# Graph network: the edge stage's variance in mid-step, two values kept in PSUM, and the edges' end in five lots

## The chip, the cores and the metric

One NeuronCore of a Trainium2 chip runs the whole program in one launch. The metric is device time in microseconds (us). Engines are named as the profile names them: PE (TensorE), DVE (VectorE), ACT (ScalarE), POOL (GpSimd) and SP, which only issues DMAs here.

## What is computed

Four graph layers run one after the other over 3125 nodes with 64 features, each followed by a residual sum and a layer norm. The change touches layers two and three. Layer three (`L2_gnn`) works on 103125 edges (padded to 103424; `source` and `target` are `src` and `dst`, and the kernel walks the edges in the order of `dst`):

```
d = gelu(layer_norm(x @ Wd1 + bd1, g1, b1))          # x: 3 numbers of each edge
d = gelu(layer_norm(d @ Wd2 + bd2, g2, b2))
logits = (features @ W1)[target] - (features @ W2)[source] + d
e = exp(logits - segment_max(logits, target)[target])
a = e / segment_sum(e, target)[target]
out = segment_sum(a * ((features @ W3)[source] + d), target)
```

In layer two (`L1_gnn`) each weight is exp(leaky_relu(s_src[src] + s_dst[dst])); the kernel computes it densely over blocks of nodes.

## The kernel before, in words

`graph_net_kernel` calls the stages in order. A stage is one block in which every engine has its own program; engines meet at semaphores only, and each works off its list strictly in order. Inside a stage `then(...)` (class `Count`) raises a counter after an instruction and makes the next one on that engine wait for it.

**score_sums (lines 1615 to 1706).** 25 blocks of 128 nodes. ACT computes `relu` and `exp` in two column parts (`bend`, `exp`, lines 1656 and 1663), DVE multiplies by the edge counts, PE adds into seven PSUM banks (line 1140), POOL copies a block's values. ACT's loop runs twice the body per turn, and a table load stands at line 1663 in each turn.

**edge_softmax (lines 1812 to 2192).** The edges are cut into two halves of equal length; features of the first lie in partitions 0 to 63, those of the second in 64 to 127, and 101 steps of 512 columns walk both at once. Buffers are double, `s` is a step's parity, `c` its number. In step `c`:

- POOL gathers the rows `W2x, W3x` of 2 x 4 x 128 source nodes with eight indirect DMAs (line 1884), for step c+2 while step c runs; it needs the indices that DVE copies (line 2062) and the transposes of the last use of the buffer.
- PE (`step`, line 2023) does `turn_in(c)`: four transposes into the bank `w2p` (line 1976), four into `w3p` (line 1980); `turn_out(c-1)`: eight transposes of the two sums `s0`, `s1` into `rp` in two halves (line 2002), with `linear_b(c+2)` (line 2015, second linear layer) between them; `linear_a(c+3)` (line 2009); `turn_counts(c)` (line 1988), six or seven bfloat16 transposes that prepare a matrix for the last layer; and last `variance(c+2)` (line 2020), a 128x128 averaging matmul over the squares in `sq`. Matmuls in float32 show as two instructions each.
- DVE: `lg = dn - w2p` (line 2084), indices, `v3 = dn + w3p` (line 2087), the scan of the running maximum `mx` (line 2092), `dec = lg - mx`, the two clamps (lines 2099, 2101), `ev = e * v3` (line 2104), the scan `s0` of the denominators (line 2107), `norm(c+1)` (line 2068), the scan `s1` of the numerators (line 2112).
- ACT: two copies of `rp` to `rows` (line 2155), the exps of `e` and `dec` (lines 2146, 2148), the copy of the counts (line 2164), Ln and Exp of the variance of c+1 (lines 2131, 2133), the square of c+2 (line 2127), a table load and the gelu of c+1 (line 2137, writes `dn`), the gelu of c+3 (line 2122), a table load (line 2141).
- SP loads attributes, segment starts and counts, and stores `rows`, `lg`, `mx` and the transposed counts.

The scans carry the value across steps and restart where a new target begins. What ends up at a target's last edge is its numerator and denominator.

**end_edges (lines 2195 to 2331).** From the degrees it derives the last edge of each of the 25 x 128 targets (DVE on 25 columns; two small matmuls), gathers the 25 x 128 rows of sums (POOL, line 2315), and after the fifth gather two single values per partition, the maxima at one target's end (line 2320). One target can straddle the two halves of the edges; its sums in the first half (`mid`) and in the second are rescaled with exps of the maxima's difference. `stra` is 1 at that target alone, `has` is 1 where a target has edges. Before the change all targets go through the rescaling: `a` and `b_` are factors on 128 x 25 x 64, `m` the reciprocal of the denominator. Then comes `x = x + result` and the layer norm (`layernorm_stats`, lines 539 to 546, ACT's root, reciprocal, product). Wide operations are 1600 elements per partition. The next stage, `sage_values`, begins when this one has ended.

## Time and profile before

| what | value |
|---|---|
| three runs | 2754.14, 2741.14, 2754.15 us, median 2754.14 us |
| the profiled execution | 2751.1 us, of which the span 2749.2 us |
| mean granted clock of PE over the span | 0.793 of full speed |
| busy share of the span | PE 64%, DVE 71%, ACT 60%, POOL 34% |
| PE busy from 1111.0 to 1245.8 us (score_sums) | 134.67 of 134.80 us |
| loop of edge_softmax, first to last step's `lg` | 1328.02 to 2415.57 us |
| end_edges, DVE's first to last instruction | 2442.16 to 2524.10 us |

A clock of 0.793 is a mean over stretches at full (2.4 GHz) and at half speed (1.2 GHz). The shares of busy time are means over stages of unlike kinds, so the stretches in the last three lines are what the change is measured against.

### The profile page before, as it was taken

What the parts mean: (1) busy time and instruction counts of PE and PEld (TensorE: products, weight loads), DVE (VectorE), ACT (ScalarE), POOL (GpSimd) and SP (SyncE); (2) the same over time, 40 slices, a digit from 0 to 9 for tenths busy, and PEclk for the clock granted to TensorE, in tenths of its full rate; (3) what the DMA queues carried; (4) which work ended last, traced back from release to release, by engine and by line L of the source; (5) the groups of instructions that cost most, each with busy time, mean ns of one, the idle gap of its engine ahead of it and who ended that gap; (6) DMA issues with size and microseconds to landing.
All of it is one profiled execution on the core that took longest, in us unless ns stands there. A gap on an engine that the chain in (4) does not pass through costs nothing. (4 is left out here: it accounts for less than half of the span.)

```text
span 2749.2 us, 36088 instructions
## 1 busy us (share of the span) xinstructions
PE 1770.5 (64%) x7293; PEld 1037.3 (38%) x7307; DVE 1960.8 (71%) x3397; ACT 1657.0 (60%) x2267; POOL 944.8 (34%) x935
## 2 busy tenths in 40 slices
PE   2466666379986773994666666676666666620846
PEld 1144444344442221333334443443344434410846
DVE  4598988479987995782577777777777777757244
ACT  0067787434546781992687888878787878830010
POOL 1010101000000000120777777777777777750000
PEclk8688878569998996996687777778777777755868
DMA  3034544238779990880566666666666666631625
GB/s 94 25 140 164 178 165 173 86 122 273 268 234 381 426 386 1 302 294 8 156 198 189 205 192 205 196 190 198 191 202 187 191 190 205 194 94 68 242 90 221
DMA packets 349406, 517.27 MB, mean 188 GB/s; under 512 B 42339, under 2 KB 280755, under 8 KB 342891
## 3 DMA queue, kind: packets, MB, share of 16 engines
q1 hardware_dynamic: 315434, 421.04, 44.2%
q0 software_dynamic: 26720, 54.65, 8.1%
q10 hardware_dynamic: 7200, 40.96, 3.9%
q8 instruction: 24, 0.39, 0.1%
q14 instruction: 28, 0.22, 0.0%
HBM read 282.58 MB, written 236.39 MB: 189 GB/s over the span
## 5 line engine op out<-in xcount | busy, mean ns | idle before, releaser
L1884 POOL DMA_INDIRECT es_got<-w,es_idx x808 | 844.7, 1045 | 340.4 <-issue 332.5
L2020 PE MATMUL en_pv<-en_sq,avg 128*128 128x512 f32 x202 | 183.1, 1004 | 348.7 <-ACT en_sq L2127 348.7
L1483 PE MATMUL acc<-src_hot,dst_hot 128*128 128x401 f16 x1008 | 229.3, 394 | 128.2 <-DVE src_hot L1455 89.7
L1645 POOL COPY ss_val<-val 128x65 f32 (+1 forms) x25 | 25.2, 1009 | 704.6 <-POOLq L1574 599.0
L1455 DVE TENSOR_SCALAR src_hot<-iota,col_key 128x400 f16<-128x400 f16 x1008 | 248.1, 320 | 0.0
L1483 PEld LDWEIGHTS acc<-src_hot,dst_hot 128*128 128x128 f16 x1008 | 149.1, 150 | 208.4 <-issue 188.1
L2155 ACT COPY es_rows<-es_rp 128x512 f32<-128x512 f32 x202 | 118.4, 586 | 151.2 <-PE es_rp L2002 149.1
L2084 DVE TENSOR_TENSOR es_lg<-es_dn,es_w2p 128x512 f32<-128x512 f32 x101 | 69.4, 687 | 189.0 <-PE es_w2p L1976 185.9
L1126 PE MATMUL ns_acc<-ns_ring,val 128*65 128x512 f32 (+1 forms) x350 | 146.4, 561 | 57.4 <-DVE ns_ring L1108 57.4
L2020 PEld LDWEIGHTS en_pv<-en_sq,avg 128*128 128x128 f32 x202 | 41.2, 255 | 368.4 <-issue 356.6
L2002 PE MATMUL es_rp<-ident,es_s 128*128 128x128 f32 x808 | 162.3, 337 | 6.8 <-DVE es_s L2112 4.6
L2002 PEld LDWEIGHTS es_rp<-ident,es_s 128*128 128x128 f32 x808 | 131.8, 182 | 80.5 <-ACT es_rows L2155 62.6
L868 PE MATMUL pd_dn<-hT 66*128 66x512 f32 (+1 forms) x350 | 151.8, 588 | 9.1 <-DVE pd_self_least L1006 5.0
L1512 ACT COPY cbuf<-acc 128x401 f32<-128x401 f32 x200 | 98.5, 492 | 92.0 <-PE acc L1483 45.8
L1551 POOL COPY deg_part<-cbuf 128x4 f32 x50 | 33.4, 668 | 332.7 <-ACT cbuf L1512 332.7
L1140 PE MATMUL ss_acc<-ss_w,ss_val 128*65 128x512 f32 (+1 forms) x350 | 134.6, 547 | 0.1
L2015 PE MATMUL en_pb<-en_d,blk 128*128 128x512 f32 x202 | 131.9, 741 | 0.9 <-ACT en_d L2122 0.9
L1976 PEld LDWEIGHTS es_w2p<-ident,es_got 128*128 128x128 f32 x404 | 86.9, 226 | 119.5 <-issue 111.1
L2141 ACT ACT_TABLE_LOAD x102 | 130.9, 1283 | 1.8
L2137 ACT ACT_TABLE_LOAD x101 | 129.6, 1283 | 1.8
L2107 DVE TENSOR_TENSOR_SCAN es_s<-es_dec,es_s,es_e 128x512 f32<-128x512 f32 x101 | 129.7, 1284 | 0.0
L2092 DVE TENSOR_TENSOR_SCAN es_mx<-es_lg,es_mx,es_pen 128x512 f32<-128x512 f32 x101 | 128.8, 1275 | 0.0
(497 smaller groups left out, 4178.7 us busy)
## 6 DMA issues: line engine op xcount, KB each, us to landing
rows<-es_rows SPq DMA_DIRECT2D x202, 256.0 KB, 2.7
...
ns_cnt<-counts_part SPq DMA_DIRECT2D x25, 1600.0 KB, 10.6
...
lg_plane<-es_lg SPq DMA_DIRECT2D x101, 256.0 KB
top_plane<-es_mx SPq DMA_DIRECT2D x101, 256.0 KB
...
```

Source lines behind the costliest of these rows:

```text
L868: nc.tensor.matmul(dn[:, i, 0:w], k["hT"][0:W66, 1, n * P:(n + 1) * P], k["hT"][0:W66, 0, a:a + w], start=True, stop=True).then_inc(prods, 1)
L1126: last = nc.tensor.matmul(acc[0:W65, i, 0:w], k["val"][:, n, 0:W65], ring[:, n % 4, a:a + w], start=False, stop=False, skip_group_check=True)
L1140: last = nc.tensor.matmul(acc[0:W65, i, 0:w], val[:, s, :], w_[:, s, a:a + w], start=False, stop=False, skip_group_check=True)
L1455: TS(src_hot[:, s, i, 0:PART].unsqueeze(1), k["iota16"][:, 0:PART].unsqueeze(1), k["col_key"][:, bass.ds(BATCH * b + i, 1)], None, ALU.is_ ...
L1483: last = nc.tensor.matmul(flat[:, bass.ds(places[i], PART + 1)], dst_hot[:, s, :, i], src_hot[:, s, i, 0:PART + 1], start=False, stop=Fals ...
L1884: pool.indirect_dma_start(got[:, s, t, half * 2 * F:(half + 1) * 2 * F], None, d["w23"], bass.IndirectOffsetOnAxis(ap=idx[:, s, half, t:t ...
L2002: last = nc.tensor.transpose(to[:, i, :, :], x[:, s, t * P:(t + 1) * P], k["ident"][:, :])
L2015: nc.tensor.matmul(pb[:, s, :], blk2[:, :], d1[:, :], start=True, stop=True).then_inc(lin_b, 1)
L2020: nc.tensor.matmul(pv[:, :], avg[:, :], sq[:, :], start=True, stop=True).then_inc(var, 1)
L2107: nc.vector.tensor_tensor_scan(s0[:, s, :], dec[:, s, :], e[:, s, :], s0[:, o, BANK - 1:BANK], ALU.mult, ALU.add).then_inc(s0_ready, 1)
L2137: nc.scalar.activation(dn[:, s, :], dn[:, s, :], ACT.Gelu, scale=pc[:, 2:3], bias=pc[:, 3:4])\
L2141: nc.scalar.preload_act_table_set("natural_log_exp_and_others")
```

## The change

It does five things:

- in `score_sums` ACT loads its table once ahead of the loop by an explicit instruction;
- in `edge_softmax` PE runs `variance(c + 1)` after `turn_out`, then `turn_counts(c)`, then `linear_a(c + 3)`, where `linear_a`, `turn_counts`, `variance(c + 2)` stood;
- `v3` and `ev` are written in place into the PSUM bank `w3p`, and the scan of `s1` reads them there; the transposes into `w3p` wait for that scan of the step before (`s1_ready`);
- `end_edges` gathers the last row of the straddling target as a third single gather (`own`), picks its column of `w1` with a product and 25 accumulating matmuls, and corrects that target alone on 64 elements; all other targets take the plain quotient (`alone = has - stra`);
- the gathers count on five semaphores, and the quotient, the sum and the layer norm run in five lots of 6, 6, 6, 4 and 3 columns, each when its gathers have landed; the norm's squares are made on ACT, and a lot's last product waits for the next lot's centring.

Declarations in `end_edges` are left out of the diff.

```diff
@@ -1662,6 +1662,7 @@
         act.sem_inc(waited, 1)
         nc.scalar.activation(z[:, s, cs], z[:, s, cs], ACT.Exp, scale=0.8,
                              bias=k["sdst"][:, 1, bass.ds(2 * h + s, 1)]).then_inc(exped[s][c], 1)
+    nc.scalar.preload_act_table_set("exp_and_others")
     bend(0, 0)
     with act.Fori(0, NBK // 2) as h:
         for s in range(2):
@@ -1819,11 +1820,9 @@
         dn = sb("es_dn", [P, 2, BANK])
         pen = sb("es_pen", [P, 2, BANK], BF16)
         lg = sb("es_lg", [P, 2, BANK])
-        v3 = sb("es_v3", [P, 2, BANK])
         mx = sb("es_mx", [P, 2, BANK + 1])
         dec = sb("es_dec", [P, 2, BANK])
         e = sb("es_e", [P, 2, BANK])
-        ev = sb("es_ev", [P, 2, BANK])
         s0 = sb("es_s0", [P, 2, BANK])
         s1 = sb("es_s1", [P, 2, BANK])
         rows = sb("es_rows", [P, 2, CT, 2, ROW])
@@ -1975,7 +1974,7 @@
         for t in range(CT):
             last = nc.tensor.transpose(w2p[:, t * P:(t + 1) * P], got[:, s, t, 0:4 * F:2], k["ident"][:, :])
         last.then_inc(turned2, 1)
-        pe.wait_ge(v3_ready, c)
+        pe.wait_ge(s1_ready, c)
         for t in range(CT):
             last = nc.tensor.transpose(w3p[:, t * P:(t + 1) * P], got[:, s, t, 1:4 * F:2], k["ident"][:, :])
         last.then_inc(turned3[s], 1)
@@ -2030,19 +2029,17 @@
             next_b()
         else:
             turn_out(h + s - 1, 1 - s, next_b)
+        if left >= 1:
+            variance(c + 1)
+            turn_counts(h, s)
         if left >= 3:
             linear_a(h + 1 + s, 1 - s)
-        if left >= 1:
-            turn_counts(h, s)
-        if left >= 2:
-            variance(c + 2)
     linear_a(0, 0)
     linear_b(0, 0, None)
     linear_a(0, 1)
     variance(0)
     linear_b(1, 1, None)
     linear_a(1, 0)
-    variance(1)
     pe.wait_ge(id_made, 1)
     steps(pe, step)
     turn_out(NCH // 2, 0, lambda: None)
@@ -2084,7 +2081,7 @@
         nc.vector.tensor_tensor(lg[:, s, :], dn[:, s, :], w2p[:, :], ALU.subtract).then_inc(lg_ready, 1)
         indices(h + 1, s)
         dve.wait_ge(turned3[s], h + 1)
-        nc.vector.tensor_tensor(v3[:, s, :], dn[:, s, :], w3p[:, :], ALU.add).then_inc(v3_ready, 1)
+        nc.vector.tensor_tensor(w3p[:, :], dn[:, s, :], w3p[:, :], ALU.add).then_inc(v3_ready, 1)
         dve.wait_ge(pen_loaded[s], 32 * h + 32)
         nc.vector.tensor_copy(mx[:, s, 0:1], mx[:, o, BANK:BANK + 1]).then_inc(carry, 1)
@@ -2101,7 +2098,7 @@
         nc.vector.tensor_scalar(dec[:, s, :], dec[:, s, :], 0.0, None, ALU.max).then_inc(dec_in, 1)
         dve.wait_ge(e_ready, c + 1)
         dve.wait_ge(v3_ready, c + 1)
-        nc.vector.tensor_tensor(ev[:, s, :], e[:, s, :], v3[:, s, :], ALU.mult).then_inc(ev_ready, 1)
+        nc.vector.tensor_tensor(w3p[:, :], e[:, s, :], w3p[:, :], ALU.mult).then_inc(ev_ready, 1)
         dve.wait_ge(dec_ready, c + 1)
         dve.wait_ge(rows_turned, 2 * c)
         nc.vector.tensor_tensor_scan(s0[:, s, :], dec[:, s, :], e[:, s, :], s0[:, o, BANK - 1:BANK],
@@ -2109,7 +2106,7 @@
         if left >= 1:
             norm(c + 1, o)
         dve.wait_ge(ev_ready, c + 1)
-        nc.vector.tensor_tensor_scan(s1[:, s, :], dec[:, s, :], ev[:, s, :], s1[:, o, BANK - 1:BANK],
+        nc.vector.tensor_tensor_scan(s1[:, s, :], dec[:, s, :], w3p[:, :], s1[:, o, BANK - 1:BANK],
                                      ALU.mult, ALU.add).then_inc(s1_ready, 1)
         dve.wait_ge(s0_ready, c + 1)
         dve.wait_ge(s1_ready, c + 1)
@@ -2192,33 +2189,39 @@
+LOTS = ((0, 6), (6, 12), (12, 18), (18, 22), (22, NBK))
...
@@ -2251,49 +2254,69 @@
     then(TT(stra, stra, t2, ALU.mult))
     then(TT(stra, stra, has, ALU.mult))
     then(TT(t2, stra, last_, ALU.mult))
-    then(V.tensor_reduce(there[:, :], t2, AX.X, ALU.add), "there")
+    then(V.tensor_reduce(there[:, 0:1], t2, AX.X, ALU.add), "there")
+    then(TT(alone, has, stra, ALU.subtract))
     dve.wait_ge(iotad, 1)
     then(V.tensor_copy(plane[:, :], planei[:, :]))
     dve.wait_ge(summed, 1)
-    then(TS(there[:, :], pp[:, 2, 0:1], -MID, 0.0, ALU.add, ALU.max))
-    then(TT(plane[:, :], plane[:, :], there[:, :], ALU.add))
-    then(V.tensor_copy(spot[:, :], plane[:, :]), "spot")
+    then(V.tensor_copy(spot[:, 1:2], pp[:, 2, 0:1]))
+    then(TS(there[:, 1:2], pp[:, 2, 0:1], -MID, 0.0, ALU.add, ALU.max))
+    then(TT(plane[:, :], plane[:, :], there[:, 1:2], ALU.add))
+    then(V.tensor_copy(spot[:, 0:1], plane[:, :]), "spot")
+    then(TT(a[:, :, :], w1[:, :, :], spread(stra), ALU.mult), "picks")
     dve.wait_ge(loaded, 48)
-    dve.wait_ge(top_got, 32)
+    dve.wait_ge(top_got, 48)
     then(TT(tops[:, :], tops[:, :], lasts[:, :], ALU.max))
     then(TS(diag[:, 0, :], k["ident"][:, F:2 * F], tops[:, 0:1], None, ALU.mult))
     then(TS(diag[:, 1, :], k["ident"][:, 0:F], tops[:, 2:3], None, ALU.mult), "diag")
+    dve.wait_ge(picked, 1)
+    then(V.tensor_copy(w1s, pp[:, 4, 0:F]))
     dve.wait_ge(spread_tops, 1)
     then(V.tensor_copy(both[:, :, :].rearrange("p a f -> p (a f)"), pp[:, 3, 0:2 * F]))
-    m1, m2 = (both[:, i, :].unsqueeze(1).to_broadcast([P, NBK, F]) for i in range(2))
-
-    then(TT(l2[:, :, :], w1[:, :, :], m2, ALU.add))
-    then(TT(a[:, :, :], w1[:, :, :], m1, ALU.add))
-    then(TT(l2[:, :, :], l2[:, :, :], a[:, :, :], ALU.subtract))
-    then(TS(a[:, :, :], l2[:, :, :], 0.0, -1.0, ALU.max, ALU.mult))
-    then(TS(b_[:, :, :], l2[:, :, :], 0.0, None, ALU.min))
-    then(TT(a[:, :, :], a[:, :, :], spread(stra), ALU.mult), "shifts")
-    dve.wait_ge(gathered, 16 * NBK)
-    s0, s1 = (r[:, :, i * F:(i + 1) * F] for i in range(2))
-    z0, z1 = (mid[:, i * F:(i + 1) * F].unsqueeze(1).to_broadcast([P, NBK, F]) for i in range(2))
-    dve.wait_ge(asem, 2)
-    then(TT(b_[:, :, :], b_[:, :, :], spread(stra), ALU.mult))
-
-    then(TT(m[:, :, :], s0, a[:, :, :], ALU.mult))
-    then(TT(l2[:, :, :], b_[:, :, :], z0, ALU.mult))
-    then(TT(m[:, :, :], m[:, :, :], l2[:, :, :], ALU.add))
-    then(V.reciprocal(m[:, :, :], m[:, :, :]))
-    then(TT(m[:, :, :], m[:, :, :], spread(has), ALU.mult))
-
-    then(TT(a[:, :, :], a[:, :, :], s1, ALU.mult))
-    then(TT(b_[:, :, :], b_[:, :, :], z1, ALU.mult))
-    then(TT(a[:, :, :], a[:, :, :], b_[:, :, :], ALU.add))
-    then(TT(a[:, :, :], a[:, :, :], m[:, :, :], ALU.mult))
+
+    then(TT(l2, w1s, both[:, 1, :], ALU.add))
+    then(TT(sh, w1s, both[:, 0, :], ALU.add))
+    then(TT(l2, l2, sh, ALU.subtract))
+    then(TS(fac[:, 0, :], l2, 0.0, -1.0, ALU.max, ALU.mult))
+    then(TS(fac[:, 1, :], l2, 0.0, None, ALU.min), "shifts")
+    dve.wait_ge(asem, 1)
+    then(TT(den, own[:, 0:F], fac[:, 0, :], ALU.mult))
+    then(TT(ex, mid[:, 0:F], fac[:, 1, :], ALU.mult))
+    then(TT(den, den, ex, ALU.add))
+    then(V.reciprocal(den, den))
+    then(TT(num, own[:, F:2 * F], fac[:, 0, :], ALU.mult))
+    then(TT(ex, mid[:, F:2 * F], fac[:, 1, :], ALU.mult))
+    then(TT(num, num, ex, ALU.add))
+    then(TT(num, num, den, ALU.mult))
+    then(TT(a[:, :, :], spread(stra), num.unsqueeze(1).to_broadcast([P, NBK, F]), ALU.mult))
     then(TT(x[:, :, :], x[:, :, :], a[:, :, :], ALU.add))
-    layernorm_stats(nc, then, x[:, :, :], a, t1, t2, "var")
-    dve.wait_ge(asem, 3)
-    then(V.reciprocal(t1, nr))
-    then(TT(x[:, :, :], x[:, :, :], spread(t1), ALU.mult))
+
+    def wide(col_, lo, hi):
+        return col_[:, lo:hi].unsqueeze(2).to_broadcast([P, hi - lo, F])
+
+    def normed(g):
+        lo, hi = LOTS[g]
+        dve.wait_ge(rooted, g + 1)
+        then(V.reciprocal(t1[:, lo:hi], nr[:, lo:hi]))
+        then(TT(x[:, lo:hi, :], x[:, lo:hi, :], wide(t1, lo, hi), ALU.mult))
+
+    for g, (lo, hi) in enumerate(LOTS):
+        s0, s1 = (r[:, lo:hi, i * F:(i + 1) * F] for i in range(2))
+        xs, as_ = x[:, lo:hi, :], a[:, lo:hi, :]
+        dve.wait_ge(gathered[g], 16 * (hi - lo))
+        then(V.reciprocal(as_, s0))
+        then(TT(as_, as_, wide(alone, lo, hi), ALU.mult))
+        then(TT(as_, as_, s1, ALU.mult))
+        then(TT(xs, xs, as_, ALU.add))
+        then(V.tensor_reduce(mean[:, lo:hi], xs, AX.X, ALU.add))
+        then(TS(mean[:, lo:hi], mean[:, lo:hi], 1 / F, None, ALU.mult))
+        then(TT(xs, xs, wide(mean, lo, hi), ALU.subtract), f"centred{g}")
+        if g >= 1:
+            normed(g - 1)
+        dve.wait_ge(squared, g + 1)
+        then(V.tensor_reduce(var[:, lo:hi], as_, AX.X, ALU.add))
+        then(TS(var[:, lo:hi], var[:, lo:hi], 1 / F, LN_EPS, ALU.mult, ALU.add), f"var{g}")
+    normed(len(LOTS) - 1)
 @block.tensor
 def _(pe):
@@ -2302,7 +2325,11 @@
     nc.tensor.matmul(pp[:, 0, 0:NBK], k["upper"][:, :], deg[:, :], start=True, stop=True)
     nc.tensor.matmul(pp[:, 1, 0:NBK], k["ones"][:, :], deg[:, :], start=True, stop=True).then_inc(prods, 1)
     pe.wait_ge(dsem, at_["there"])
-    nc.tensor.matmul(pp[:, 2, 0:1], k["ones"][:, :], there[:, :], start=True, stop=True).then_inc(summed, 1)
+    nc.tensor.matmul(pp[:, 2, 0:1], k["ones"][:, :], there[:, 0:1], start=True, stop=True).then_inc(summed, 1)
+    pe.wait_ge(dsem, at_["picks"])
+    for b in range(NBK):
+        last = nc.tensor.matmul(pp[:, 4, 0:F], k["ones"][:, :], a[:, b, :], start=b == 0, stop=b == NBK - 1)
+    last.then_inc(picked, 1)
     pe.wait_ge(dsem, at_["diag"])
     nc.tensor.matmul(pp[:, 3, 0:2 * F], k["ones"][:, :], diag[:, :, :].rearrange("p a f -> p (a f)"),
                      start=True, stop=True).then_inc(spread_tops, 1)
@@ -2313,22 +2340,26 @@
     pool.wait_ge(dsem, steps["dve"]["idx"])
     for b in range(NBK):
         pool.indirect_dma_start(r[:, b, :], None, d["rows"],
-                                bass.IndirectOffsetOnAxis(ap=idx[:, b:b + 1], axis=0)).then_inc(gathered, 16)
+                                bass.IndirectOffsetOnAxis(ap=idx[:, b:b + 1], axis=0)).then_inc(gathered[lot[b]], 16)
         if b == 4:
             pool.wait_ge(dsem, steps["dve"]["spot"])
             for got_, plane_ in ((tops, "top_plane"), (lasts, "lg_plane")):
                 pool.indirect_dma_start(got_[:, 0:1], None,
                                         d[plane_].rearrange("p (e o) -> (p e) o", o=1),
                                         bass.IndirectOffsetOnAxis(ap=spot[:, 0:1], axis=0)).then_inc(top_got, 16)
+            pool.indirect_dma_start(own[:, :], None, d["rows"],
+                                    bass.IndirectOffsetOnAxis(ap=spot[:, 1:2], axis=0)).then_inc(top_got, 16)
 @block.scalar
 def _(act):
     at_ = steps["dve"]
     act.wait_ge(dsem, at_["shifts"])
-    nc.scalar.activation(a[:, :, :], a[:, :, :], ACT.Exp).then_inc(asem, 1)
-    nc.scalar.activation(b_[:, :, :], b_[:, :, :], ACT.Exp).then_inc(asem, 1)
-    act.wait_ge(dsem, at_["var"])
-    nc.scalar.sqrt(nr, t2).then_inc(asem, 1)
+    nc.scalar.activation(fac[:, :, :], fac[:, :, :], ACT.Exp).then_inc(asem, 1)
+    for g, (lo, hi) in enumerate(LOTS):
+        act.wait_ge(dsem, at_[f"centred{g}"])
+        nc.scalar.activation(a[:, lo:hi, :], x[:, lo:hi, :], ACT.Square).then_inc(squared, 1)
+        act.wait_ge(dsem, at_[f"var{g}"])
+        nc.scalar.sqrt(nr[:, lo:hi], var[:, lo:hi]).then_inc(rooted, 1)
 HID = 2 * F
```

PE in the loop of the edge stage, one step from `turn_in` on (`es_w2p`, `es_w3p`: `turn_in`; `es_rp`: `turn_out`; `en_pb`: `linear_b`; `en_pa`: `linear_a`; `es_cp`: `turn_counts`; `en_pv`: `variance`). Before, with the rows of register and semaphore work left out:

```order
L1976 MATMUL es_w2p<-ident,es_got 128x128 x4
L1980 MATMUL es_w3p<-ident,es_got 128x128 x4
...
L2002 MATMUL es_rp<-ident,es_s 128x2x64 x4
...
L2015 MATMUL en_pb<-en_d,blk 128x512
...
L2002 MATMUL es_rp<-ident,es_s 128x2x64 x4
...
L2009 MATMUL en_pa<-en_attr,blk 128x512
...
L1988 MATMUL es_cp<-es_id,es_cin 128x128 x7
...
L2020 MATMUL en_pv<-en_sq,avg 128x512
```

The same piece of the changed kernel:

```order
L1975 MATMUL es_w2p<-ident,es_got 128x128 x4
L1979 MATMUL es_w3p<-ident,es_got 128x128 x4
...
L2001 MATMUL es_rp<-ident,es_s 128x2x64 x4
...
L2014 MATMUL en_pb<-en_d,blk 128x512
...
L2001 MATMUL es_rp<-ident,es_s 128x2x64 x4
...
L2019 MATMUL en_pv<-en_sq,avg 128x512
...
L1987 MATMUL es_cp<-es_id,es_cin 128x128 x7
...
L2008 MATMUL en_pa<-en_attr,blk 128x512
```

The variance matmul moved from the end of the step, right ahead of the next step's `w2p` transposes, to the place behind the second half of `turn_out`, and works on the set of the step before; the transposes of the counts and `linear_a` now come behind it.

DVE in `end_edges` of the changed kernel, from the straddling target's correction to the end of the first lot (`ee_r`: gathered rows; `ee_a`: result; `ee_one`: the one row's values; `ee_col`: 25-column values):

```order
L2291 TENSOR_TENSOR ee_a<-ee_col,ee_one 128x1600
L2292 TENSOR_TENSOR x<-x,ee_a 128x1600
L2307 RECIPROCAL ee_a<-ee_r 128x384
L2308 TENSOR_TENSOR ee_a<-ee_a,ee_col 128x384
L2309 TENSOR_TENSOR ee_a<-ee_a,ee_r 128x384
L2310 TENSOR_TENSOR x<-x,ee_a 128x384
L2311 TENSOR_REDUCE ee_col<-x 128x6
L2312 TENSOR_SCALAR ee_col<-ee_col 128x6
L2313 TENSOR_TENSOR x<-x,ee_col 128x384
L2317 TENSOR_REDUCE ee_col<-ee_a 128x6
L2318 TENSOR_SCALAR ee_col<-ee_col 128x6
```

Two operations stay 1600 wide ahead of the lots; the reciprocal, the products and the norm, which were 1600 wide, are now 384 wide (256 and 192 in the last two lots) and come once per lot.

## Rows read from the trace of the kernel before

**Rows 1.** The page's first line: the span of the profiled execution.
```profile
span 2749.2 us, 36088 instructions
```

**Rows 2.** Waits, 1340 to 2400 us: engine line <- releaser: us, times, longest.
```profile
PE en_pv L2020 <- ACT en_sq L2127: 340.3, 97, 4.3
...
DVE es_lg L2084 <- PE es_w2p L1976: 172.9, 93, 4.5
```

**Rows 3.** Timeline of DVE: start, us, engine, line, operation [idle before <- releaser].
```profile
1328.02 0.69 DVE L2084 TENSOR_TENSOR es_lg<-es_dn,es_w2p 128x512 f32<-128x512 f32 x1 [4.40 <-PE es_w2p L1976]
...
1664.63 0.69 DVE L2084 TENSOR_TENSOR es_lg<-es_dn,es_w2p 128x512 f32<-128x512 f32 x1 [0.99 <-ACT es_dn L2137]
...
1675.77 0.69 DVE L2084 TENSOR_TENSOR es_lg<-es_dn,es_w2p 128x512 f32<-128x512 f32 x1 [1.99 <-PE es_w2p L1976]
...
2415.57 0.69 DVE L2084 TENSOR_TENSOR es_lg<-es_dn,es_w2p 128x512 f32<-128x512 f32 x1 [1.88 <-PE es_w2p L1976]
```

**Rows 4.** Timeline of PE, one step and the variance before it.
```profile
1662.37 1.12 PE L2020 MATMUL en_pv<-en_sq,avg 128*128 128x512 f32 x2 [3.27 <-ACT en_sq L2127]
...
1665.83 1.50 PE L2015 MATMUL en_pb<-en_d,blk 128*128 128x512 f32 x2
...
1667.17 0.60 PE L2002 MATMUL es_rp<-ident,es_s 128*128 128x128 f32 x4
...
1668.76 0.56 PE L1988 MATMUL es_cp<-es_id,es_cin 128*128 128x128 bf16 x7
...
1672.51 2.07 PE L2020 MATMUL en_pv<-en_sq,avg 128*128 128x512 f32 x2 [3.19 <-ACT en_sq L2127]
```

**Rows 5.** Timeline of ScalarE (ACT) in the same step.
```profile
1669.67 0.89 ACT L2164 COPY es_cout<-es_cp 128x896 bf16<-128x896 bf16 x1
...
1671.71 0.67 ACT L2127 ACTIVATE en_sq<-en_pb,pc 128x512 f32<-128x512 f32 x1
...
1673.69 0.81 ACT L2137 ACTIVATE es_dn<-es_dn,pc 128x512 f32<-128x512 f32 x1
```

**Rows 6.** Timeline of DVE: norm, second scan, next step's scan of the maximum.
```profile
1671.84 0.75 DVE L2068 SCALAR_TENSOR_TENSOR es_dn<-en_pb,pc,en_rs 128x512 f32<-128x512 f32 x1 [0.66 <-ACT en_rs L2133]
...
1672.50 1.28 DVE L2112 TENSOR_TENSOR_SCAN es_s<-es_dec,es_s,es_ev 128x512 f32<-128x512 f32 x1
...
1677.18 1.27 DVE L2092 TENSOR_TENSOR_SCAN es_mx<-es_lg,es_mx,es_pen 128x512 f32<-128x512 f32 x1
```

**Rows 7.** POOL's gathers: their group in 1340 to 2400 us, then its timeline.
```profile
L1884 POOL DMA_INDIRECT es_got<-w,es_idx x772 | 808.1, 1047 | 252.5 <-issue 244.6 <-DVE es_idx L2062 7.9
...
1619.90 0.94 POOL L1884 DMA_INDIRECT es_got<-w,es_idx  x1 [2.84 <-issue]
...
1677.35 1.86 POOL L1884 DMA_INDIRECT es_got<-w,es_idx  x1 [0.31 <-issue]
```

**Rows 8.** Timeline of end_edges, DVE and POOL.
```profile
2455.55 0.16 DVE L2263 TENSOR_TENSOR ee_tops<-ee_tops,ee_lasts 128x3 f32<-128x3 f32 x1 [8.75 <-DMA ee_lasts<-lg_plane,ee_spot]
...
2457.57 1.83 DVE L2270 TENSOR_TENSOR ee_l<-w1x,ee_both 128x1600 f32<-128x1600 f32 x1
...
2458.23 1.99 POOL L2315 DMA_INDIRECT ee_r<-rows,ee_idx  x1 [0.30 <-issue]
...
2484.97 1.83 DVE L2280 TENSOR_TENSOR ee_b<-ee_b,ee_col 128x1600 f32<-128x1600 f32 x1 [17.93 <-DMA ee_r<-rows,ee_idx]
...
2492.41 10.15 DVE L2285 RECIPROCAL ee_m<-ee_m 128x1600 f32<-128x1600 f32 x1
...
2522.28 1.82 DVE L2296 TENSOR_TENSOR x<-x,ee_col 128x1600 f32<-128x1600 f32 x1
```

**Rows 9.** Group of DVE's operations on 64 elements: xcount, busy us, mean ns.
```profile
L2469 DVE TENSOR_TENSOR agg<-agg,n_acc 128x64 f32 x100 | 22.1, 221 | 3.7 <-DVE agg L2466 0.3
```

**Rows 10.** score_sums: busy us of PE, PEld, DVE, ACT, POOL; PEclk; table loads.
```profile
1111.00:1245.80 134.80, 134.67 (x352) 46.76 (x352) 111.31 (x73) 122.70 (x84) 24.37 (x23) 1.00 0.82 288
...
L1663 ACT ACT_TABLE_LOAD x12 | 15.4, 1283 | 0.4 <-ACT ss_z L1656 0.2
```

25 lines of the change are left out of this document (14 added, 11 removed).

## The prediction

> **What bounds the kernel now.** The page first: the span is 2749.2 us [rows 1]. The execution that was profiled took 2751.1 us, 1.9 us of it around the span, and the median of the three runs is 2754.14, 3 us more. The change touches three stretches, so I read each by itself.
>
> The *edge loop* is 101 steps. DVE's subtraction `lg` opens each step; it starts at 1328.02 in step 0 and at 2415.57 in step 99 [rows 3], so a step lasts 10.985 us. The list of waits over 1340 to 2400 us [rows 2] shows `lg` waiting 172.9 us for PE's transposes into `w2p`, and PE's variance matmul waiting 340.3 us for ScalarE's square. The reader is to see one serial chain. ScalarE's square ends, at 1672.38 say, PE then runs the variance pair (2.07 us), then the `w2p` transposes [rows 4, 5], and only then can `lg` start, though the gelu that it also needs ended at 1674.50 [rows 5], 1.27 us before `lg` at 1675.77. One step earlier the variance pair took 1.12 us [rows 4], and `lg` (1664.63) came after 10.0 us. Steps with the short pair lie near 10.0 to 10.4 us, steps with the long one near 11.1. So the variance matmul, and how fast PE is clocked at its turn, sets the step.
>
> Right behind stands POOL. Its eight gathers a step take 0.95 us each with 0.30 between them, 10.0 us. In the list of groups they average 808.1/772 = 1.047 us busy and 0.327 idle [rows 7], 10.99 us for eight: POOL never rests, and the time left over lies *inside* gathers. The one at 1677.35 lasted 1.86 us, beside the scan of the running maximum [rows 6], which reads two SBUF tensors. This recurs at the same place of most steps. In 7 of the 101 steps it also stands still for 2.84 us within a group [rows 7].
>
> *end_edges* (2442 to 2524 us): DVE waits 17.93 us for the last of 25 gathers, then does a serial list of operations on all 1600 elements: 1.83 us each, and 10.15 us for the reciprocal [rows 8].
>
> *score_sums*: PE is busy 134.67 of 134.80 us at full clock [rows 10].
>
> **The change, part by part.**
> *Table preloaded in score_sums.* It takes 12 loads of 1.283 us, 15.4 us, off ScalarE [rows 10]. PE covers them, so the gain is 0. If PE's cover were gone it could be up to 15; I keep 1 for the range.
>
> *Variance in mid-step.* The variance of set c+1, whose square was made in the step before, now runs after the second half of `turn_out`, and the counts' transposes and `linear_a` after it. The pair leaves the chain square to `lg`. What is late next is ScalarE: from `lg` at 1664.63 its work runs to the end of the gelu at 1674.50, and `lg` can follow 0.03 us later, a step of 9.90 us. Two things are queued behind the moved matmul. First the counts' transposes: in the rows the second `turn_out` half starts 2.54 us after `lg` and takes 0.60 [rows 4]; ScalarE's table load now ends some 0.25 us later against `lg`, so the variance starts near 3.4 and with 1.12 us and 0.56 us of transposes ends near 5.0, just as ScalarE wants them (1669.67, 5.04 after `lg`, [rows 5]). Second, `linear_b` took 1.50 us where part of it was slow against about 1.07; when it is slow, 0.4 us goes into the step. SP waits for `linear_a` and for the counts' transposes only to load data of a later step: 0. That is 9.9 to 10.3 us from PE and ScalarE, and 10.0 plus 0.1 to 0.2 of blocked gather from POOL. I take 10.25 for an ordinary step, the larger of the two. The 7 standstills of POOL had slack to hide in; now nearly all of 2.5 us shows, with a fraction more for the late data: 0.2 us a step. Together 10.45, against 10.985: 0.535 x 100 = **53 us**. Bounds: 10.1 (88 us) and 10.85 (13 us).
>
> *Operands in PSUM.* `v3` and `ev` are kept in the bank of `w3p`, and the second scan reads them there. Reading PSUM costs nothing visible: `lg` reads it in 0.69 us, and the three-operand form takes 0.75 [rows 3, 6]. Writing PSUM from DVE and scanning out of it have no row. Bounds: 0 to 0.06 us each by those rows; I take 0, since DVE's chain has slack. PE's `w3p` transposes now wait for the second scan (1672.50 + 1.28, so 9.15 us after `lg`) and end near 10.3, 0.4 us into the next step; `v3` needs them at 0.75. That wait also holds `turn_out`, which needed the same scan anyway. Cost 0; if the slack of 0.35 us is used up, every 0.1 us over costs 10 us in all.
> The rows show a gather stretched beside a scan over two SBUF tensors. The Trainium skill ("SBUF — State Buffer", section "SBUF: two separate sides") calls the port pair of DVE and GpSimd "an exclusive lock, not a bandwidth split", and counts a DVE operation with two SBUF inputs only against GpSimd work that reads SBUF. By that the product and the second scan leave POOL alone once they read PSUM. The trace agrees on the stretch; which operations cause it no row separates.
>
> *end_edges in lots.* I start at 2455.55, where DVE resumed after the two top gathers [rows 8]. Now it waits for a third (1.25 us later), and the new product `w1 * stra` (1.83 us, two SBUF tensors) stretches one gather ahead of them as at 2458.23 (1.99 instead of 0.95), up to 1.8 us: **+3.0**. Up to the row at 2457.57 the work stays, 2.0 us, with one copy more, 0.3. Then 13 operations on one row of 64 elements: 0.221 us by the nearest row [rows 9] and 0.035 between them, 3.4; the reciprocal's extra and one exp, 0.6; two wide operations, 3.7. The 25 matmuls that pick the straddling row run beside the wait for the gathers. Lots: per 1600 elements the reciprocal costs 10.0 and seven wide operations 1.67 each, 11.7; each of five lots repeats fixed costs, 11 operations of about 0.16 and as many gaps, 2.2, so 11; the first square is waited for, and the last root, 1.0. Sum 33.7. From the anchor 3.0+2.3+3.4+0.6+3.7+33.7 = 46.7 us, against 2524.10-2455.55 = 68.55: **22 us** gained. DVE then bounds, since the 28th gather is issued near 2486 and the fourth lot begins near 2492. Bounds: 14 (lots wait for stretched gathers) and 30 (small operations at half this price).
>
> Sum: 53 + 22 = 75 us. 2751.1 - 75 = 2676 for an execution like the profiled one, 2679 on the scale of the median. I give 2678.
>
> **Rivals.**
> *POOL paces.* The gathers keep their stretches because the maximum's scan, which makes them, is unchanged. For: they add 0.8 us a step now [rows 7]. Against: in short steps they nearly vanish, so they fill time rather than make it. Step 10.85: 13 + 22, **2719**. 20%.
> *PE's clock.* In these rows PE idles 3.2 us before the variance, and the variance then takes 2.07. After the change the idle time lies before the `w2p` transposes and `linear_b`, which would then run slow in each step: 10.7 us, 28 + 22, **2704**. 15%. The Trainium skill ("TensorE: Matmul & The Clock Gate", section "The HAM clock gate") says the throttled state is the default and activity releases it; so merely moving the matmul would not end the slow stretches. The trace agrees as far as both pairs above go.
> *Slower: the counts behind the variance.* At half clock through `linear_b`, `turn_out`, variance and transposes, the variance would start near 4.3 and end near 6.2, the counts come at 7.1, and ScalarE, which wants them at 5.0, stands 2.1 us with Ln, Exp, square and gelu queued behind: steps of 12.0 us, +101 - 22, **2833**. It decides from a mean step of 11.2 us, three slow steps in five. Against: in these rows that stretch is the fast one (0.56 and 0.60 us). 5%.
> *The queue frees itself.* With two operations fewer on SBUF no gather is stretched, steps of 10.1 us: 88 + 22, **2644**. 10%.
>
> **How the numbers follow.** My forecast has 50%. The range 2650 to 2722 takes in the bounds of both sums and the first two rivals, about 83%. 0.5% (14 us) is about what a measurement tells from no change: slower 5%; within it 7%, where POOL paces and the lots bring little; faster 88%.
>
> **What would show it.** After: steps of 10.2 to 10.6 us; the variance waiting on PE, not on the square; `lg` released by the gelu or by gathers in place of `w2p` behind the variance; few gathers over 1.1 us; ScalarE's copy of the counts with little idle time before it; end_edges some 60 us from 2442's counterpart with DVE busy almost throughout; score_sums as long as before. Wrong if the step stays near 11, if scans out of PSUM exceed 1.35 us, or if DVE waits for gathers between lots.

## The result, and the profile after

The changed kernel took 2686.77 us (median of four runs, 2685.07 to 2693.32), the kernel before in the same rounds 2752.28 us: a ratio of 0.9755, 95% interval [0.9728, 0.9782]. Forecast were 2678 us, between 2650 and 2722. The execution that was profiled took 2685.07 us; its span is 66.0 us shorter than that of before [rows 1].

The page's first line:

```profile
span 2683.2 us, 36349 instructions
```

The list of waits over 1340 to 2360 us (engine, line, releaser: us in total, times, longest):

```profile
PE es_w2p L1975 <- DMA es_got<-w,es_idx: 274.3, 96, 7.5
POOL es_got L1883 <- issue: 230.2, 695, 3.4
DVE es_lg L2081 <- ACT es_dn L2134: 77.8, 73, 1.4
DVE es_lg L2081 <- PE es_w2p L1975: 51.9, 23, 5.1
```

Against [rows 2], which run on to 2400 us: the 340.3 us in which PE's variance waited for ScalarE's square are gone from the list. In their place PE's transposes into `w2p` wait, in nearly every step, for the gathered rows; and `lg` is released by the gelu 73 times and by `w2p` 23 times, where it was `w2p` 93 times.

The timeline, first and hundredth `lg`, one ordinary step and one long one:

```profile
1326.78 0.69 DVE L2081 TENSOR_TENSOR es_lg<-es_dn,es_w2p 128x512 f32<-128x512 f32 x1 [1.97 <-ACT es_dn L2134]
...
2161.27 0.69 DVE L2081 TENSOR_TENSOR es_lg<-es_dn,es_w2p 128x512 f32<-128x512 f32 x1 [1.42 <-PE es_w2p L1975]
2162.46 1.33 PE L2014 MATMUL en_pb<-en_d,blk 128*128 128x512 f32 x2
2162.67 1.27 DVE L2089 TENSOR_TENSOR_SCAN es_mx<-es_lg,es_mx,es_pen 128x512 f32<-128x512 f32 x1
2163.40 1.30 POOL L1883 DMA_INDIRECT es_got<-w,es_idx  x1 [0.30 <-issue]
2163.63 0.60 PE L2001 MATMUL es_rp<-ident,es_s 128*128 128x128 f32 x4
2164.07 1.02 PE L2019 MATMUL en_pv<-en_sq,avg 128*128 128x512 f32 x2
2169.13 1.27 DVE L2109 TENSOR_TENSOR_SCAN es_s<-es_dec,es_s,es_w3p 128x512 f32<-128x512 f32 x1
2171.53 0.69 DVE L2081 TENSOR_TENSOR es_lg<-es_dn,es_w2p 128x512 f32<-128x512 f32 x1 [1.13 <-ACT es_dn L2134]
...
2202.70 0.69 DVE L2081 TENSOR_TENSOR es_lg<-es_dn,es_w2p 128x512 f32<-128x512 f32 x1 [1.42 <-PE es_w2p L1975]
2202.95 0.94 POOL L1883 DMA_INDIRECT es_got<-w,es_idx  x1 [3.42 <-issue]
2215.24 1.12 PE L1975 MATMUL es_w2p<-ident,es_got 128*128 128x128 f32 x4 [7.50 <-DMA es_got<-w,es_idx]
2216.70 0.69 DVE L2081 TENSOR_TENSOR es_lg<-es_dn,es_w2p 128x512 f32<-128x512 f32 x1 [4.86 <-PE es_w2p L1975]
2374.71 0.69 DVE L2081 TENSOR_TENSOR es_lg<-es_dn,es_w2p 128x512 f32<-128x512 f32 x1 [0.92 <-DVE es_s L2109]
```

The variance starts 2.80 us after `lg`, right behind the transposes of `rp`, with nothing to wait for. The step lasts (2374.71 - 1326.78)/99 = 10.585 us, against 10.985 [rows 3]: 39.6 us in 99 steps. The step from 2161.27 to 2171.53, 10.26 us, is an ordinary one; the pair 2202.70, 2216.70 is a step of 14.0 us. It follows a standstill of POOL of 3.42 us; the data of its group land late, `w2p` waits 7.50 us and `lg` waits for `w2p`.

end_edges, DVE and POOL:

```profile
2406.36 1.83 DVE L2266 TENSOR_TENSOR ee_a<-w1x,ee_col 128x1600 f32<-128x1600 f32 x1
2406.56 2.44 POOL L2342 DMA_INDIRECT ee_r<-rows,ee_idx  x1 [0.30 <-issue]
2419.28 0.19 DVE L2269 TENSOR_TENSOR ee_tops<-ee_tops,ee_lasts 128x3 f32<-128x3 f32 x1 [11.10 <-DMA ee_own<-rows,ee_spot]
2429.54 2.55 DVE L2307 RECIPROCAL ee_a<-ee_r 128x384 f32<-128x384 f32 x1
2436.71 2.55 DVE L2307 RECIPROCAL ee_a<-ee_r 128x384 f32<-128x384 f32 x1
2442.23 1.10 POOL L2342 DMA_INDIRECT ee_r<-rows,ee_idx  x1 [0.30 <-issue]
2462.60 0.36 DVE L2301 TENSOR_TENSOR x<-x,ee_col 128x192 f32<-128x192 f32 x1
```

No lot's first reciprocal has an idle time before it: DVE never waits for gathers between lots, as the wait of 17.93 us of [rows 8] has no counterpart. The next stage's first operation stands 62.0 us after this stage's first, 82.5 before: 20.5 us.

Where the 66.0 us come from: 39.6 in 99 steps, 20.5 in end_edges, 1.2 at the start of the loop (1326.78 against 1328.02). The other 4.7 us lie around these; most of them is the rest of the program behind end_edges, 219.7 us here and 224.5 before. That is scatter: the same program profiled again (below) spent 222.9 us there.

### The profile page after: what moved, and what is told of

It is laid out like the page before. It is cut to its first block and busy times, and to the rows that moved or that the text cites. A ratio compares the mean times of both kernels' runs of the same rounds, so it can differ in the third digit from the quotient of the medians.

```text
span 2683.2 us, 36349 instructions
## 1 busy us (share of the span) xinstructions
PE 1781.9 (66%) x7343; PEld 1051.2 (39%) x7357; DVE 1957.4 (73%) x3446; ACT 1639.3 (61%) x2264; POOL 917.6 (34%) x936
## 5 line engine op out<-in xcount | busy, mean ns | idle before, releaser
L1883 POOL DMA_INDIRECT es_got<-w,es_idx x808 | 801.7, 992 | 342.6 <-issue 318.5
L1975 PE MATMUL es_w2p<-ident,es_got 128*128 128x128 f32 x404 | 104.8, 406 | 291.4 <-DMA es_got<-w,es_idx 291.1
L1645 POOL COPY ss_val<-val 128x65 f32 (+1 forms) x25 | 40.8, 1636 | 691.0 <-POOLq L1574 600.8
L1975 PEld LDWEIGHTS es_w2p<-ident,es_got 128*128 128x128 f32 x404 | 69.5, 216 | 373.3 <-issue 357.2
L2001 PEld LDWEIGHTS es_rp<-ident,es_s 128*128 128x128 f32 x808 | 153.3, 205 | 119.8 <-ACT es_rows L2152 103.7
L2001 PE MATMUL es_rp<-ident,es_s 128*128 128x128 f32 x808 | 193.9, 387 | 7.4 <-DVE es_s L2109 4.4
L2014 PE MATMUL en_pb<-en_d,blk 128*128 128x512 f32 x202 | 182.3, 1002 | 4.6 <-ACT en_d L2119 4.2
L2065 DVE SCALAR_TENSOR_TENSOR es_dn<-en_pb,pc,en_rs 128x512 f32<-128x512 f32 x101 | 75.8, 751 | 73.7 <-ACT en_rs L2130 73.7
```

The source lines that it names most:

```text
L1883: pool.indirect_dma_start(got[:, s, t, half * 2 * F:(half + 1) * 2 * F], None, d["w23"], bass.IndirectOffsetOnAxis(ap=idx[:, s, half, t:t ...
L1975: last = nc.tensor.transpose(w2p[:, t * P:(t + 1) * P], got[:, s, t, 0:4 * F:2], k["ident"][:, :])
L2001: last = nc.tensor.transpose(to[:, i, :, :], x[:, s, t * P:(t + 1) * P], k["ident"][:, :])
L2014: nc.tensor.matmul(pb[:, s, :], blk2[:, :], d1[:, :], start=True, stop=True).then_inc(lin_b, 1)
```

## The experiments

All ratios are to the kernel before, each with its 95% interval. "Ordinary" steps are those under 11.2 us between two `lg`, counted over 97 steps (the first two and the last are left out).

### The parts by themselves

**end_edges alone.** The new stage put into the kernel before.

> The kernel before with the new end_edges alone (lots, one-row correction); edge stage and score_sums as before. Theory: the two parts of the change are separate stages and add up, so this one gives what end_edges showed between its first and last DVE operation in the two traces, 81.9 - 61.5 = 20.5 us: a ratio to the kernel before of 0.9925, and with the edge-only kernel's gain it makes 66 us. Rival: some of the 20 us is an effect of the faster edge stage (DMA queues emptier at its end), then under 15 us, ratio over 0.9945.

Measured 0.9925 [0.9902, 0.9948], 20.6 us; the stage takes 62.0 us in its trace, as in the changed kernel. The parts are separate. The interval just reaches the rival's 0.9945, but the stage's own 62.0 us are the theory's.

**The edge stage and the preload, with the old end_edges.**

> The changed kernel with the old end_edges: variance in mid-step, operands in PSUM, table preload. Theory: 66 - 20.5 = 45 us less than the kernel before, ratio 0.9835 (40 in the 100 periods of the loop, 1 at its start, the rest around it). Rival: the stages are coupled and the last one pays back some of it, then less than 35 us, ratio over 0.987.

Measured 0.9822 [0.9796, 0.9848], 49 us; a step of 10.51 us. As expected.

**PE's order alone.**

```diff
+                    if left >= 1:
+                        variance(c + 1)
+                        turn_counts(h, s)
                     if left >= 3:
                         linear_a(h + 1 + s, 1 - s)
-                    if left >= 1:
-                        turn_counts(h, s)
-                    if left >= 2:
-                        variance(c + 2)
```

> The kernel before with PE's order alone changed: variance of the next set in mid-step, ahead of the counts' transposes and linear_a; v3 and ev stay in SBUF, the w3p transposes wait for v3 as before. Theory (my prediction's): the chain square, variance, w2p, lg set the step, so the order alone gives the whole gain of the loop, a step near 10.6 us, 40 us, ratio 0.985; the PSUM operands bring 0. Rival (POOL paces): POOL is never idle in either trace, the step is its eight gathers plus their stretches; with the product and the second scan still on two SBUF operands, gathers go on being stretched beside three scans, the step stays at 10.8 us or more, gain under 20 us, ratio over 0.993.

Measured 0.9884 [0.9855, 0.9913], 32 us; a step of 10.68 us. It is neither the theory nor the rival: the order is the larger part of the gain, but not the whole of it. Its interval lies above that of the edge stage (0.9796 to 0.9848), so the PSUM operands do bring something on top: 17 us by the medians, 10 to 17 by the steps (10.68 against 10.585, 10.55 and 10.51 in three traces of the same edge code). In its trace 14 stretched gathers (over 1.1 us) lie beside the product `ev` and 11 beside the second sum scan; in the changed kernel's none do. The number of stretched gathers is nearly the same with and without the PSUM operands, but the mean gather is longer without them. The groups of gathers over 1340 to 2360 us, of this run, of the run before it (same order, operands in PSUM) and of the changed kernel (count, busy us, mean ns):

```profile
L1884 POOL DMA_INDIRECT es_got<-w,es_idx x768 | 769.4, 1002 | 251.6 <-issue 233.4 <-DVE es_idx L2060 18.3
```

```profile
L1883 POOL DMA_INDIRECT es_got<-w,es_idx x779 | 767.6, 985 | 253.3 <-issue 231.4 <-DVE es_idx L2059 21.9
L1883 POOL DMA_INDIRECT es_got<-w,es_idx x773 | 767.4, 993 | 254.0 <-issue 230.2 <-DVE es_idx L2059 23.8
```

Eight gathers are 0.07 to 0.14 us shorter, which goes most of the way to the 0.10 to 0.17 us between the steps. That this is the cause is likely by these figures; no run changes it by itself.

**PSUM operands alone.** `v3` and `ev` in `w3p`, PE's old order.

```diff
-                    pe.wait_ge(v3_ready, c)
+                    pe.wait_ge(s1_ready, c)
...
-                    nc.vector.tensor_tensor(ev[:, s, :], e[:, s, :], v3[:, s, :], ALU.mult)
+                    nc.vector.tensor_tensor(w3p[:, :], e[:, s, :], w3p[:, :], ALU.mult)
```

> The kernel before with v3 and ev in the bank of w3p alone, w3p's transposes waiting for the second scan; PE's old order. Theory: the chain through the variance is untouched, a step of 10.98 us as before, ratio 1.000 within 0.002. Rival (POOL paces): only 12 of some 750 gathers were stretched beside the product or the second scan in the trace before, 75 beside the scan of the maximum, so even then at most 5 us, but if blocked gathers shift their phase the step could go to 10.8, 18 us, ratio 0.993. A third way: the wait of w3p on the second scan costs, then over 1.003.

Measured 0.992 [0.9894, 0.9946], 22 us, where my theory had none; the size is the rival's. The step is 10.85 us, so the loop of the trace gives 13 of them; the execution that was profiled took 2746.27 us, 8.5 more than the median of its runs. The long steps that follow a standstill are gone from its trace: no step of the 97 is over 12 us, where before there are seven of 12.3 to 13.7. The ordinary step is no shorter, 10.82 us against 10.76. The standstills themselves last 1.39 us in place of 2.5 to 2.9:

```profile
1473.48 0.95 POOL L1882 DMA_INDIRECT es_got<-w,es_idx  x1 [1.39 <-issue]
```

Why they are shorter stays open. The rival's reason, fewer stretched gathers, does not show in them: as many lie beside the scan of the maximum as before.

**The preload alone.**

> The kernel before with the one line in score_sums that preloads ScalarE's table for exp. Theory: PE is busy for 134.67 of 134.80 us of that stage, ScalarE hides behind it: ratio 1.000 within 0.003. Rival: ScalarE's 15 us of table loads show in the stage's first blocks, 0.995.

Measured 1.0007 [0.9987, 1.0027]: nothing. PE is busy for 136.00 of 136.00 us of the stage.

### Taking one gather out

Seven gathers a step instead of eight, in the changed kernel and in the kernel before. The rows of one quarter of the second half's edges are then missing from the results; nothing else of the step's work is left out. The edit is the same in both (the counts in the waits and the zeros for the missing rows are not shown):

```diff
                     for t in range(CT):
-                        for half in range(2):
+                        for half in range(2 if t < CT - 1 else 1):
```

> The changed kernel with seven gathers a step in place of eight (the last quarter of the second half's rows is left at zero, so that part of each step's input is not gathered). Theory: in the changed kernel the eight gathers pace the loop; with seven, POOL needs 8.75 us a step and gets idle time, and the loop falls to what ScalarE's chain sets, 9.9 to 10.1 us: 50 us less than the changed kernel, ratio to the kernel before 0.957. The standstills belong to the count of gathers: one each 16 steps, and hidden. Rival 1 (PE's clock paces): step stays at 10.4 or more, ratio over 0.970. Rival 2: the standstill belongs to the loop's iterations or to time: it stays at each 14 steps.

> The kernel before with seven gathers a step in place of eight (the same quarter is not gathered). Theory (my prediction's account of the kernel before): the chain square, variance, w2p, lg sets the step and POOL's stretches only fill time; so the step stays between 10.7 and 11 us, ratio 0.99 to 1.00. Rival (POOL paces already in the kernel before, 10.0 + 0.73 of stretch + 0.24 of standstill = 10.98): the step falls to what the variance chain alone sets when gathers give way, 10.5 or less, ratio under 0.982.

Measured 0.963 [0.9581, 0.9678] and 0.9915 [0.9889, 0.9941]. In the changed kernel with seven gathers the list of waits over 1340 to 2360 us has:

```profile
PE es_w3p L1979 <- DVE es_s L2111: 263.1, 99, 3.7
DVE es_lg L2083 <- ACT es_dn L2136: 101.4, 97, 1.3
POOL es_got L1883 <- DVE es_idx L2061: 78.5, 96, 1.0
```

and its timeline (two `lg`, and the one of step 0 and of step 99):

```profile
1330.33 0.69 DVE L2083 TENSOR_TENSOR es_lg<-es_dn,es_w2p 128x512 f32<-128x512 f32 x1 [1.96 <-ACT es_dn L2136]
...
1944.48 0.69 DVE L2083 TENSOR_TENSOR es_lg<-es_dn,es_w2p 128x512 f32<-128x512 f32 x1 [1.13 <-ACT es_dn L2136]
1944.88 2.07 PE L2014 MATMUL en_pb<-en_d,blk 128*128 128x512 f32 x2 [0.29 <-ACT en_d L2121]
1954.47 0.69 DVE L2083 TENSOR_TENSOR es_lg<-es_dn,es_w2p 128x512 f32<-128x512 f32 x1 [0.96 <-ACT es_dn L2136]
...
2343.42 0.69 DVE L2083 TENSOR_TENSOR es_lg<-es_dn,es_w2p 128x512 f32<-128x512 f32 x1 [0.92 <-DVE es_s L2111]
```

A step of 10.233 us; `lg` waits for the gelu and for no transposes; POOL now waits for its indices, so it has a lead. This is the floor that the chain through DVE and ScalarE sets, a little over the 9.9 to 10.1 expected, and the 0.957 expected lies outside the interval too. Part of the difference is the time from the gelu's end to `lg`, which was reckoned at 0.03 us. It is 0.40 and 0.23 us for the two `lg` above:

```profile
1943.27 0.81 ACT L2136 ACTIVATE es_dn<-es_dn,pc 128x512 f32<-128x512 f32 x1
1953.43 0.81 ACT L2136 ACTIVATE es_dn<-es_dn,pc 128x512 f32<-128x512 f32 x1
```

All 97 steps are ordinary, 10.00 and 10.45 to 10.49 in turn. `linear_b` takes 2.07 us in the steps of 10.00 us as in those of 10.48, so its slow time does not make the difference.

The kernel before with seven gathers (its list over 1340 to 2360 us):

```profile
PE en_pv L2020 <- ACT en_sq L2129: 332.1, 94, 4.3
DVE es_lg L2086 <- PE es_w2p L1976: 152.8, 88, 2.0
POOL es_got L1884 <- DVE es_idx L2064: 113.9, 87, 1.6
```

Its first and hundredth `lg`:

```profile
1330.61 0.69 DVE L2086 TENSOR_TENSOR es_lg<-es_dn,es_w2p 128x512 f32<-128x512 f32 x1 [1.95 <-ACT es_dn L2139]
...
2400.33 0.69 DVE L2086 TENSOR_TENSOR es_lg<-es_dn,es_w2p 128x512 f32<-128x512 f32 x1 [0.97 <-ACT es_dn L2139]
```

Here too POOL has idle time, the variance waits as before, and the step is (2400.33 - 1330.61)/99 = 10.805 us, as the theory had it. So PE's chain through the variance did pace the kernel before, as I had read it; but 10.805 is its price, not 10.985. The other 0.18 us was the gathers'. The standstills come every 112 gathers in all these traces (14 steps of eight, 16 steps of seven): they go by the count of gathers, and not by steps or time.

| step, us | gathers: 8 | 7 | the 8th gather costs |
|---|---|---|---|
| kernel before | 10.985 | 10.805 | 0.18 |
| changed kernel | 10.585 | 10.233 | 0.35 |

The chain became 0.57 us shorter by the order and the PSUM operands together, and 0.17 us of that went to the gathers.

### One lot in place of five

```diff
-LOTS = ((0, 6), (6, 12), (12, 18), (18, 22), (22, NBK))
+LOTS = ((0, NBK),)
```

> The changed kernel with one lot of 25 gathers in end_edges in place of five; the one-row correction stays. Theory: DVE waits until the last gather lands, near 2445.8 in the trace's time (2443.3 its issue's end, 2.5 to land), then 21.7 us of wide operations and 2.0 for square and root: end near 2470.5 against 2463, 7 us slower than the changed kernel, ratio to the kernel before 0.978. So of end_edges' 20.5 us the correction of one row brings two thirds and the lots one third. Rival: five lots repeat so much fixed cost that one lot is as fast, within 2 us.

Measured 0.9782 [0.9746, 0.9819]; the stage takes 69.8 us in its trace against 62.0, so the lots bring 7.8 and the one-row correction 12.7, close to what was expected. DVE waits and then does the list as one:

```profile
2444.25 10.15 DVE L2307 RECIPROCAL ee_a<-ee_r 128x1600 f32<-128x1600 f32 x1 [15.36 <-DMA ee_r<-rows,ee_idx]
```

### More operands in PSUM

If scans over two SBUF tensors stretch gathers, those left could go the same way. `e` went into `w2p` (and `v3` back into SBUF, so that the product still has one operand of each kind). One of the changed lines:

```diff
-                    nc.vector.tensor_scalar(e[:, s, :], dec[:, s, :], 0.0, None, ALU.min)
+                    nc.vector.tensor_scalar(w2p[:, :], dec[:, s, :], 0.0, None, ALU.min)
```

> The changed kernel with e in the bank of w2p and v3 back in SBUF, so that the product and both sum scans have one operand in PSUM each and only the scan of the maximum reads two SBUF tensors (w2p's next transposes wait for the first sum scan). Theory: 46 of the 60 stretched gathers of the changed kernel lie beside the scan of the maximum and stay, 14 beside the first sum scan go: at most 6 us less than the changed kernel; more likely they move to the scan of the maximum and nothing is gained, 0 to 3 us. Rival: w2p's new wait is felt, 3 us more.

Measured 0.9815 [0.9783, 0.9848] beside 0.9774 for the changed kernel in the same rounds. The intervals overlap, but the medians are 12.7 us apart, and four of the six runs are slower than every one of the changed kernel: slower, the rival's side. Its reason did not show: no wait of PE for the first sum scan stands in its list. What costs in the trace is the minimum itself, 0.69 us into PSUM where it took 0.43 from SBUF to SBUF, on the way to ScalarE's exp; the shortest steps are 10.23 us where they were 10.00. And the stretches only moved: 70 lie beside the scan of the maximum. The step is 10.73 us.

Then the penalty, spread over the partitions by a matmul into the bank of the variance:

```diff
+                    pe.wait_ge(lned, c + 1)
+                    nc.tensor.matmul(pv[:, :], sel[:, :], pen[:, s, :], start=True, stop=True).then_inc(spread_pen, 1)
...
-                    nc.vector.tensor_tensor_scan(mx[:, s, 1:BANK + 1], lg[:, s, :], pen[:, s, :],
+                    nc.vector.tensor_tensor_scan(mx[:, s, 1:BANK + 1], lg[:, s, :], pv[:, :],
```

> The changed kernel with the penalty row spread over the partitions by one bf16 matmul of PE into the bank of the variance, between its Ln and the next variance; the scan of the maximum then reads one SBUF tensor and one in PSUM. Theory: POOL's gathers lose the stretches beside that scan (46 of 60), POOL needs some 10.0 us a step against the 10.23 of ScalarE's chain that the run with seven gathers showed, so it gains a lead of 0.2 us a step and the standstills hide behind it: a step near 10.3, 25 us less than the changed kernel, ratio to the kernel before 0.967. Rival 1: blocked gathers only move to other operations on two SBUF tensors (the subtraction behind the scan, the first sum scan), step 10.5, under 10 us. Rival 2: the matmul at PE's place ahead of w2p, at half clock, and the variance waiting for the scan lengthen PE's chain: no gain or slower.

Measured 0.9763 [0.9731, 0.9794], a step of 10.515: no different from the changed kernel; rival 1. No gather is stretched beside the scan of the maximum now, but 43 are beside the minimum, 17 beside the first sum scan and 6 beside the subtraction. One of the 43:

```profile
2026.91 0.43 DVE L2108 TENSOR_SCALAR es_e<-es_dec 128x512 f32<-128x512 f32 x1
2026.98 1.17 POOL L1884 DMA_INDIRECT es_got<-w,es_idx  x1 [0.30 <-issue]
```

The minimum ended at 2027.34; the gather ended 0.81 us behind that. The ordinary step is down to 10.26 us, the chain's floor, and the standstills (3.0 to 3.5 us) still show, in eight long steps. My sum was wrong in this: between them POOL needs 10.0 plus 0.2 of stretch against 10.23, so it has no lead to hide them in.

**Both at once.**

> Both of these at once: every scan and the product have one operand in PSUM. Theory: no scan blocks a gather; step 10.25 to 10.3, 25 to 32 us less than the changed kernel, ratio to the kernel before 0.965, and under five stretched gathers beside a scan. Rival: the subtraction and the min and max on SBUF tensors block gathers in the scans' place, and it is no faster than the version with the penalty alone.

Measured 0.9713 [0.9683, 0.9744], beside the changed kernel in the same rounds:

> The changed kernel itself, in the same rounds as the three others: ratio to the kernel before 0.9755 as measured first, so that the three stand against it directly.

0.9774 [0.9743, 0.9805]. The version with both has the median 2675.69 us against 2690.63: 15 us faster, and 11 us faster than the penalty alone. It is the fastest that I found, but the 25 to 32 us of the theory did not come. The spans of the two traces differ by 3.4 us only (2682.7, 2686.1) and the steps by 0.05 (10.50, 10.55), but the execution that was profiled was the slowest of its six (2684.56 us), so the trace shows less than the whole gain. It does show in what the version differs: the ordinary step is longer, 10.42 us, with the minimum at 0.69 us, and only three of its 97 steps are over 12 us, as one expects if POOL gains a lead in a step longer than its 10.0 us and some stretch. As in the theory, no gather is stretched beside a scan. As in the rival, others took the scans' place: all 79 stretched gathers lie beside one operation, the subtraction `dec` that still reads two SBUF tensors:

```profile
1963.78 1.27 DVE L2101 TENSOR_TENSOR_SCAN es_mx<-es_lg,es_mx,en_pv 128x512 f32<-128x512 f32 x1
1963.96 0.94 POOL L1884 DMA_INDIRECT es_got<-w,es_idx  x1 [0.30 <-issue]
1965.16 0.69 DVE L2106 TENSOR_TENSOR es_dec<-es_lg,es_mx 128x512 f32<-128x512 f32 x1
1965.21 1.46 POOL L1884 DMA_INDIRECT es_got<-w,es_idx  x1 [0.30 <-issue]
1965.89 0.69 DVE L2108 TENSOR_SCALAR es_w2p<-es_dec 128x512 f32<-128x512 f32 x1
```

## Why the prediction was right, and where it was not

The direction, the size and both places were right: 75 us forecast, 66.0 between the two spans. The loop's share came out near in part by luck, as the second and third points show. Point by point:

- *Preload*: 0 forecast, 0 measured.
- *Variance in mid-step, 53 us*. The mechanism was right, and so were its signs: the variance waits for PE and not for the square, the gelu releases `lg`, ScalarE finds its counts ready. The loop gave 39.6. Three things were mis-sized. The ordinary step is 10.31 us, not 10.25; the chain through ScalarE alone, reckoned at 9.90 at its shortest, is 10.23 by the run with seven gathers. The long steps cost 0.27 us a step on top, not 0.2: a standstill of 3.4 us costs the step behind it nearly 4. And the sentence that "the 7 standstills of POOL had slack to hide in" was wrong: the kernel before lost 0.18 us a step to the gathers, as the run with seven shows, so the chain had less to give back than I counted. The list of the periods of `lg` would have shown it: seven of 12.3 to 13.7 us, in a mean of 10.985.
- *Operands in PSUM, 0*. This is the step that failed. My bounds looked only at the operations' own durations (0 to 0.06 us each; `v3` now takes 0.744 on average against 0.682 in the run with PE's order alone, the others are unchanged) and at their slack. The longer `v3` does have a price: in 29 of the 97 steps it takes over 0.8 us, and the scan behind it starts up to 0.19 us later. One such step:

```profile
1548.59 0.69 DVE L2081 TENSOR_TENSOR es_lg<-es_dn,es_w2p 128x512 f32<-128x512 f32 x1 [0.96 <-ACT es_dn L2134]
1549.34 0.87 DVE L2084 TENSOR_TENSOR es_w3p<-es_dn,es_w3p 128x512 f32<-128x512 f32 x1
```

No trace with `v3` in SBUF has any such step; why it happens is not shown. What the operands do to POOL I put at nothing. With this price paid, they are worth 17 us beside the new order and 22 us by themselves, by the medians (10 to 17 and 13 by the steps). So of the loop's gain, the order alone has some 32 us where I gave it all 53, and the total came out near because one term was too large and the other too small.
- *w3p's wait for the second scan, 0*: PE waits 21.4 us in all for it, and `lg` does not depend on it. Right.
- *end_edges, 22 us*: 20.5. From the anchor, the third gather and the stretch cost 4.4 us (17.79 us from the stage's first operation to DVE's resuming, 13.39 before) where I had 3.0; the lots took 33.4, forecast 33.7. DVE bounds, as forecast.

The rivals: *POOL paces* is the nearest to what stands in the way now. The eighth gather costs 0.35 us a step, 0.27 by the long steps behind standstills and 0.08 in ordinary ones, where the rival had named the stretches alone. *PE's clock* did go slow where the rival had it, and it cost little. The two windows (after and before; the last columns are the granted clock, the share of DMA and GB/s):

```profile
1340.00:2360.00 1020.00, 717.32 (x2752) 442.41 (x2750) 785.13 (x1256) 856.20 (x1161) 766.30 (x773) 0.74 0.68 203
```

```profile
1340.00:2400.00 1060.00, 708.84 (x2752) 433.99 (x2751) 782.00 (x1258) 860.89 (x1161) 807.60 (x772) 0.77 0.65 196
```

The granted clock is lower, 0.74 against 0.77, and the slow stretches moved from the variance (now 1.02 us in the step shown) to `linear_b` (1.005 us for one of its two matmuls on average). But with `linear_b` at 2.07 us the run with seven gathers still had steps of 10.23, and in the run with both in PSUM ordinary steps have the same length whether `linear_b` takes under 1.6 us (14 steps: 10.28 and 10.55 us in turn) or longer (80 steps: 10.27 and 10.58). In the changed kernel the slow `linear_b` does hold ScalarE in 15 of 97 steps, where it also starts late, and the exp of `e` starts 0.1 to 0.5 us late; that is 4.3 us in all, where the rival took 25 us off the gain:

```profile
1634.72 1.91 PE L2014 MATMUL en_pb<-en_d,blk 128*128 128x512 f32 x2
1637.52 0.59 ACT L2152 COPY es_rows<-es_rp 128x512 f32<-128x512 f32 x1 [1.97 <-PE es_rp L2001]
```

The Trainium skill ("TensorE: Matmul & The Clock Gate", section "The HAM clock gate") says that the throttled state is the default and activity releases it; the trace agrees so far as the slow time went to the place where PE now idles before it. *The queue frees itself* had part of it: no gather is stretched beside the product or the second scan any more, and the mean gather is shorter. But its condition, that no gather is stretched, did not come about, and its price was too large. *The counts behind the variance* did not happen: the variance ended 3.82 us after `lg`, not 6.2.
